# Where q's split halves are transposed in a software-pipelined decoder layer: at the end of their own pass, or in the next one

## The chip, the cores and the metric

One core of one Trainium2 chip runs the whole kernel. The metric is the device time of one execution, in microseconds. Engines are named as in the profile: PE does matrix products and transposes, PEld its weight loads, DVE the vector work, ACT the scalar activations and PSUM copies, POOL the GpSimd work, and SP only issues transfers. Every engine works through its own list of instructions in order; semaphores tie the lists together.

## The reference, cut to what matters

A decoder layer over x of 8 batches of 256 rows of 256 numbers, all in float32:

```python
x = x + retention(layernorm(x))              # (Q K^T * decay) V
x = x + cross_attention(layernorm(x), ctx)   # 16 heads of 16, rotary q and k, causal softmax
x = x + mixture(layernorm(x))                # 8 experts of 1024, top 2, renormalised
...
Q = Q * cos + _rotate_half(Q) * sin
K = K * cos + _rotate_half(K) * sin
scores = jnp.einsum('bhqd,bhkd->bhqk', Q, K) * scale
scores = jnp.where(causal[None, None], -jnp.inf, scores)
attn = jax.nn.softmax(scores, axis=-1)
out = jnp.einsum('bhqk,bhkd->bhqd', attn, V)
```

Where q and k meet, each is held as the sum of two float16 numbers (the rounded value and its remainder).

## The kernel before, in words

The kernel has two parts. The first takes the eight batches through retention, cross-attention and the expert gate; the second runs the experts. The change lies in the first.

**Passes.** `stages` lays the first part out as a pipeline of ten passes. In each, every engine's `body(s1, s2, s3, s0)` issues the work of three batches in an interleaved order written by hand: `s1` is the newest batch (its projections, retention, and rotating q and k), `s2` the one before (scores and exponentials of cross-attention), `s3` the one before that (attention's output, gate, records for the experts). Below, pass 0 has only `s1`, pass 1 has `s1` and `s2`, passes 2 to 7 have all three (2 to 5 are a hardware loop), pass 8 has `s2` and `s3`, pass 9 only `s3`. So `s1` of one pass is `s2` of the next.

**q and k.** For each of q and k: PE multiplies (`rows`, L742), DVE turns the product by the rotary angles in four instructions (`rotate`, L1200 to L1204; the first three read PSUM, after them `k_read` or `q_read` is signalled, after the fourth `k_turned` or `q_turned`), ACT rounds it to float16 in `split` (`round_turned`, L522, signals `k_hi` or `q_hi`), DVE subtracts for the remainder (`remainder`, L1210, signals `k_lo` or `q_lo`), PE transposes the pairs in two steps of eight (`split_pairs`, L779: `kst0`, `kst1`, `qst0`, `qst1`), and ACT copies each step to KS or QS (`copy_pairs`, L529). There is one `turned` and one `split` for both.

**Scores and exponentials.** `s2` has six units of scores (`scores`, L793 and L798), of which DVE takes the maxima (`maximum`, L1223), then six units of shifted scores (L810, L815). For each of these ACT takes the exponential (`exp`, L511), POOL zeroes the future (`mask`, L337), and `weighted_values` (L830) multiplies by the values: `pv0` needs units 0 to 2, `pv1` units 3 to 5. `pv0` and `pv1` are copied out by ACT (L497) and transposed in the next pass (`weighted_rows`, L841); DVE's `attention` (L1230, L1233) divides by the denominators, and PE transposes the result (L851).

**PSUM.** The steps in the list `FIRST` take three banks in turn, in the order of that list. Before a step writes its bank, `unit` makes PE wait until the step three places earlier in the list has been read out (`READ_OUT` names the semaphore: for `k` it is DVE's `k_read`, for `ctxT` and the transposed pairs ACT's copies).

**Filling.** Ahead of the transposes of the third normalisation's input PE runs six products (L728) whose output the transposes then overwrite.

## Time and profile before

| | |
|---|---|
| three runs | 707.92, 707.98 (median), 710.88 us |
| the profiled execution | 708.62 us, its span in the trace 707.1 us |
| PE busy | 612.7 us (87%) |
| DVE busy | 419.3 us (59%) |
| ACT busy | 287.8 us (41%) |
| POOL busy | 225.9 us (32%) |
| mean granted TensorE clock | 0.953 of full speed |

The first part runs to about 356 us of the span, the experts from there to the end. Busy shares are of the whole span; in the first part a pass takes about 36 us. A row of a timeline gives the start, the length, engine and line, what is written from what, how many instructions were merged, and in square brackets how long the engine had stood idle and what ended that.

### The profile page before, as it was taken

The page shows a single profiled execution, that of the slowest core. Times are in us where ns is not written, and L with a number is a line of the kernel's source. Part 1 is how long each engine was busy: PE and PEld are TensorE (multiplying, and loading weights), DVE is VectorE, ACT ScalarE, POOL GpSimd, SP SyncE. Part 2 cuts the span into 40 slices and gives each one's busy share as a digit, 9 for nine tenths or more (in the row PEclk, how much of TensorE's full clock was granted, in tenths as well). Part 3 has the DMA queues.
Part 4 walks back from the last instruction along what each step waited for, and adds up shares of the span by engine and source line. Part 5 has one row for each costly group of instructions (what it writes and reads, how often), then busy time and mean ns, then how long its engine had stood idle before and what let it go on. Part 6 is the DMA issues. An engine that isn't in the chain of part 4 may idle for free.

```text
span 707.1 us, 19286 instructions
## 1 busy us (share of the span) xinstructions
PE 612.7 (87%) x7344; PEld 510.5 (72%) x7345; DVE 419.3 (59%) x817; ACT 287.8 (41%) x346; POOL 225.9 (32%) x270
## 2 busy tenths in 40 slices
PE   4769897989898989775179899999999999999993
PEld 3556675757575757443168899998999999999982
DVE  6376677787778787754724553746547364644340
ACT  2535454545445454534023433425343253522320
POOL 6021335262526262633411123222322323322222
PEclk9979999999999999977579999999999999999997
DMA  8300010101016000001242262434425243221110
GB/s 258 129 0 31 1 46 32 45 24 52 15 40 213 31 16 31 20 29 45 90 158 79 44 190 43 145 90 132 100 38 190 43 141 86 37 33 29 30 28 0
DMA packets 32281, 49.25 MB, mean 70 GB/s; under 512 B 4368, under 2 KB 25744, under 8 KB 32240
## 3 DMA queue, kind: packets, MB, share of 16 engines
q1 hardware_dynamic: 20192, 31.87, 13.2%
q0 software_dynamic: 9296, 14.20, 9.8%
q10 hardware_dynamic: 2752, 2.63, 1.1%
q8 instruction: 26, 0.43, 0.3%
q14 instruction: 15, 0.12, 0.1%
HBM read 36.93 MB, written 12.67 MB: 70 GB/s over the span
## 4 chain that ended last, share of the span: by engine, by line
PE 78%; DVE 7%; ACT 6%; issue 5%; POOL 3%; DMA 1%; DVEq 0%; ACTq 0%; POOLq 0%
PE psum L1026 30%; PE psum L1037 15%; PE psum L742 9%; PE psum L798 2%; PE psum L793 2%; PE psum L751 2%; PE psum L830 2%; ACT QS L529 2%; PE psum L733 2%; PE psum L1008 2%; PE psum L867 1%; PE psum L810 1%; PE psum L815 1%; PE psum L728 1%; ACT wsplit L511 1%
## 5 line engine op out<-in xcount | busy, mean ns | idle before, releaser
L1026 PE MATMUL psum<-v,wsplit 128*128 128x128 f16 x2496 | 146.2, 221 | 2.5 <-issue 2.5
L1026 PEld LDWEIGHTS psum<-v,wsplit 128*128 128x128 f16 x2496 | 143.6, 99 | 4.0 <-issue 3.0
L1424 DVE TENSOR_TENSOR est<-psum,est 128x1024 f32<-128x1024 f32 x39 | 47.7, 1223 | 105.1 <-PE psum L1026 105.0
L459 POOL DMA_INDIRECT out_dram<-x,meta x39 | 67.6, 1732 | 94.7 <-DVE x L1467 83.1
L626 ACT ACTIVATE est<-psum 128x1024 f32<-128x1024 f32 x39 | 39.9, 1023 | 92.7 <-PE psum L1026 92.7
L1037 PE MATMUL psum<-wsplit,KS 128*128 128x256 f16 x624 | 73.7, 275 | 4.5 <-DVE x L1467 2.2
L448 POOL DMA_DIRECT2D xrec<-xs x41 | 23.4, 572 | 161.6 <-issue 153.3
L1026 PE MATMUL psum<-xn,wsplit 128*128 128x128 f16 x1248 | 71.8, 219 | 2.0 <-issue 1.9
L1026 PEld LDWEIGHTS psum<-xn,wsplit 128*128 128x128 f16 x1248 | 70.0, 98 | 4.5 <-issue 4.4
L1037 PEld LDWEIGHTS psum<-wsplit,KS 128*128 128x128 f16 x624 | 60.9, 99 | 13.5 <-issue 6.3
L1282 DVE SCALAR_TENSOR_TENSOR wsplit<-raw_w,wsplit 128x2048 f32 (+1 forms) x24 | 54.3, 2288 | 24.0 <-ACT wsplit L535 19.5
L1223 DVE TENSOR_REDUCE m<-psum 128x4 bf16<-128x1024 f32 (+1 forms) x48 | 58.3, 1217 | 12.7 <-PE psum L798 12.6
L633 ACT ACTIVATE KS<-est 128x1024 f16<-128x1024 f32 x26 | 27.4, 1054 | 61.9 <-DVE est L1424 61.9
L511 ACT ACTIVATE wsplit<-psum 128x1024 f32<-128x1024 f32 x48 | 47.5, 1022 | 9.6 <-PE psum L815 8.7
L337 POOL TENSOR_SCALAR_AFFINE_SELECT wsplit<-wsplit 128x512 f32<-128x512 f32 (+1 forms) x48 | 40.2, 844 | 33.9 <-ACT wsplit L511 33.3
L380 POOL TENSOR_SCALAR ve<-ag 128x2 f32<-128x2 f32 x24 | 9.6, 399 | 129.0 <-DVE ag L1182 129.0
L535 ACT ACTIVATE wsplit<-raw_w 128x2048 f32 (+1 forms) x24 | 45.0, 1905 | 10.7 <-PE psum L1037 8.3
L1428 DVE TENSOR_TENSOR KS<-est,KS 128x1024 f16<-128x1024 f32 x26 | 31.8, 1224 | 23.6 <-ACT KS L633 23.6
L428 POOL DMA_INDIRECT xs<-rec,dest_i x32 | 32.1, 1002 | 26.8 <-DVE dest_i L1275 19.5
L1037 PE MATMUL psum<-wsplit,QS 128*128 128x256 f16 x312 | 36.2, 273 | 1.8 <-DVE x L1467 1.2
L1037 PEld LDWEIGHTS psum<-wsplit,QS 128*128 128x128 f16 x312 | 30.1, 98 | 6.3 <-issue 2.8
L830 PE MATMUL psum<-wsplit,vone 128*32 128x128 f32 (+1 forms) x512 | 25.8, 344 | 9.4 <-POOL wsplit L337 5.3
(216 smaller groups left out, 971.6 us busy)
## 6 DMA issues: line engine op xcount, KB each, us to landing
raw_w<-in_L_ffn_w_dram SPq DMA_DIRECT2D x24, 1024.0 KB, 5.2
xrec<-xs POOLq DMA_DIRECT2D x42, 130.0 KB, 2.4
cin<-in_ctx_dram SPq DMA_DIRECT2D x8, 256.0 KB, 2.8
xin<-in_x_dram SPq DMA_DIRECT2D x8, 256.0 KB, 3.1
out_dram<-x ACTq DMA_DIRECT2D x8, 256.0 KB, 2.1
out_dram<-x,meta POOLq DMA_INDIRECT x39, 3.8
xs<-padrec ACTq DMA_DIRECT2D x4, 130.0 KB, 2.7
xs<-padrec SPq DMA_DIRECT2D x4, 130.0 KB, 3.0
```

Source lines behind the costliest of these rows:

```text
L337: return nc.gpsimd.affine_select(out=t, in_=t, pattern=pattern, compare_op=op, fill=fill, base=base_, channel_multiplier=cm)
L459: pool.indirect_dma_start(out=out_rows, out_offset=bass.IndirectOffsetOnAxis(ap=meta[k % UNROLL][:, 0:1].bitcast(U32), axis=0), in_=yw[k % ...
L511: nc.scalar.activation(dst, src, ACT.Exp, scale=SCALE).then_inc(exp_ready[u], 1)
L535: nc.scalar.activation(dst, raw_w[:, at], ACT.Copy, scale=WSCALE).then_inc(S["up_hi" if part < UP_PARTS else "down_hi"], 1)
L626: nc.scalar.activation(su[:], ring[2 * k % TURNS][:, :], ACT.Silu, scale=1.0 / WSCALE).then_inc(S["su"], 1)
L742: last = nc.tensor.matmul(r[:, j * D:(j + 1) * D], lhs[:, k, j * P:(j + 1) * P], w[:, k, :], start=(k == 0), stop=(k == KB - 1))
L830: last = nc.tensor.matmul(r[o:o + QUAD, i * T + kb * P:(i + 1) * T], vone[bt.par][:, kb * H + 8 * g + hd, :], exps[:, e0:e0 + T - kb * P], ...
L1026: last = nc.tensor.matmul(r[:, f * P:(f + 1) * P], w, rows_[:, kb, :], start=(kb == 0 and n == 0), stop=(kb == KB - 1 and n == 2))
L1037: last = nc.tensor.matmul(ring[3][:, BANK:BANK + D], rows_[:, f, :], w, start=(f == 0 and n == 0), stop=(f == FB - 1 and n == 2))
L1223: V.tensor_reduce(dst, place(f"s{u}", bt.par).rearrange("p (o i k) -> p o i k", o=2, k=nk), AX.X, ALU.max).then_inc(S["m"], 1)
L1282: V.scalar_tensor_tensor(lo, raw_w[:, at], WSCALE, hi, ALU.mult, ALU.subtract).then_inc(S["up_split" if part < UP_PARTS else "down_split"], 1)
L1424: V.tensor_tensor(h[:], ring[(2 * k + 1) % TURNS][:, :], su[:], ALU.mult).then_inc(S["h"], 1)
```

## The change

q's `qst0` and `qst1` of batch `s1` are no longer issued at the end of its own pass but in the next one, where that batch is `s2`: on PE between the products of k and of the values of the new batch. All units of scores come behind the values' product. On ACT the copies to QS move along, behind the copy of the transposed context, and q's rounding moves ahead of the exponential of unit 5. On DVE the rotation of the new k comes first in the pass, ahead of the maxima and of attention's first half. `FIRST` is put in the new order; `LATE` names the two steps that belong to the batch before, and `unit` shifts the batch by one where one of them meets another step.

```diff
-FIRST = ["ctxT", "k", "vc", "xnT", "qT", FREE, "v", "aT", "kst0", "kst1", "oT", "x1nT", "q", "qst0", "qst1"]
+FIRST = ["ctxT", "k", "qst0", "qst1", "vc", "xnT", "qT", "v", "aT", "kst0", "kst1", "oT", "x1nT", "q", FREE]
+
+LATE = ["qst0", "qst1"]
...
# ACT
                 if s1:
                     copy_out("ctxT", s1, flat(ctxT[s1.par][:]), KB * T, "ctxT_sb")
-
+                if s2:
+                    copy_pairs(s2, "qst0", QS)
+                    copy_pairs(s2, "qst1", QS)
+                if s1:
                     act.wait_ge(S["vc_ps"], s1.c)
...
                 if s2:
                     exp(s2, 4)
+                if s1:
+                    round_turned(s1, "q")
                 if s2:
                     exp(s2, 5)
-                if s1:
-                    round_turned(s1, "q")
...
-                if s1:
-                    copy_pairs(s1, "qst0", QS)
-                    copy_pairs(s1, "qst1", QS)
...
# PE, in unit
+                    if (step in LATE) != (held in LATE):
+                        c = c + 1 if step in LATE else c - 1
...
# PE
+                if s3:
+                    weighted_rows(s3, 0)
+                if s1:
+                    pe.wait_ge(S["ctxT_sb"], s1.c)
+                    rows("k", s1, ctxT[s1.par], wmat["wkT"])
+                if s2:
+                    pe.wait_ge(S["q_lo"], s2.c)
+                    split_pairs("qst0", s2)
+                    split_pairs("qst1", s2)
+                if s1:
+                    rows("vc", s1, ctxT[s1.par], wmat["wvT"])
...
-                if s1:
-                    pe.wait_ge(S["q_lo"], s1.c)
-                    split_pairs("qst0", s1)
-                    split_pairs("qst1", s1)
...
# DVE
+                if s1:
+                    if s2:
+
+                        dve.wait_ge(S["q_lo"], s2.c)
+                    rotate(s1, "k")
+                if s3:
+                    attention(s3, 0)
                 if s2:
                     maximum(s2, 0)
-                if s3:
-                    attention(s3, 0)
-                if s1:
-                    rotate(s1, "k")
                 if s2:
                     maximum(s2, 1)
```

ACT at the end of pass 6, before: the exponentials of units 4 and 5 (`wsplit<-psum`), q's rounding (`split<-turned`), the copies of `pv0` and `pv1`, the copies to QS; then pass 7 with the copy of the transposed context.

```order
L511 ACTIVATE wsplit<-psum 128x2x2x256
L511 ACTIVATE wsplit<-psum 128x2x4x128
L522 ACTIVATE split<-turned 128x32x32
L497 ACTIVATE pv_s<-psum 128x512 x2
L529 ACTIVATE QS<-psum 128x1024 x2
L497 ACTIVATE ctxT<-psum 128x512
```

The same place of the change (its lines are numbered two to five higher):

```order
L513 ACTIVATE wsplit<-psum 128x2x2x256
L524 ACTIVATE split<-turned 128x32x32
L513 ACTIVATE wsplit<-psum 128x2x4x128
L499 ACTIVATE pv_s<-psum 128x512 x2
L499 ACTIVATE ctxT<-psum 128x512
L531 ACTIVATE QS<-psum 128x1024 x2
```

q's rounding now stands between the two exponentials, and the copies to QS behind the context's.

PE from the end of pass 5 to the transposes of attention's output in pass 6, before. `wsplit,vone` is `pv1`, `ident_h,split` the pairs' transposes, `KS,QS` with `future,ident_b` a unit of scores, `ident,pv_s` the transposes of `weighted_rows`, `wkT` and `wvT` the products of k and the values:

```order
L830 MATMUL psum<-wsplit,vone 32x128 x4
L779 MATMUL psum<-ident_h,split 128x128 x16
L254 REGISTER_ALU
L254 COMPARE_AND_BRANCH
L733 MATMUL psum<-ident,cin 128x128 x4
L793 MATMUL psum<-KS,QS 128x128 x8
L798 MATMUL psum<-future,ident_b 128x512 x2
L841 MATMUL psum<-ident,pv_s 128x128 x4
L742 MATMUL psum<-wkT,ctxT 128x256 x4
L793 MATMUL psum<-KS,QS 128x128 x8
L798 MATMUL psum<-future,ident_b 128x512 x2
L841 MATMUL psum<-ident,pv_s 128x128 x4
```

The same piece of the change, from the branch of the loop on:

```order
L742 MATMUL psum<-ident,cin 128x128 x4
L850 MATMUL psum<-ident,pv_s 128x128 x4
L751 MATMUL psum<-wkT,ctxT 128x256 x4
L788 MATMUL psum<-ident_h,split 128x128 x16
L751 MATMUL psum<-wvT,ctxT 128x256 x4
L802 MATMUL psum<-KS,QS 128x128 x8
L807 MATMUL psum<-future,ident_b 128x512 x2
L850 MATMUL psum<-ident,pv_s 128x128 x4
L802 MATMUL psum<-KS,QS 128x128 x8
L807 MATMUL psum<-future,ident_b 128x512 x2
L742 MATMUL psum<-ident,xn 128x128 x4
```

The sixteen transposes went from ahead of the context's transposes to behind k's product, and units 0 and 1 of the scores from both sides of that product to behind the values'. In `FIRST` the values' product `vc` now stands three places behind `k`, so PE waits there for DVE's `k_read`; before, it waited for the copy of `qst1` of the batch before.

## Rows read from the trace of the kernel before

**Rows 1.** Who waited for whom, 40 to 325 us: total us, times, longest.

```profile
PE psum L793 <- ACT QS L529: 8.9, 8, 1.8
...
PE psum L779 <- DVE split L1210: 6.5, 2, 4.5
...
PE psum L830 <- POOL wsplit L337: 5.3, 7, 0.9
```

**Rows 2.** ACT timeline, ends of passes 2, 4 and 5: exponentials, q's rounding.

```profile
112.02 1.06 ACT L522 ACTIVATE split<-turned 128x1024 f16<-128x1024 f32 x1 [1.79 <-DVE turned L1204]
...
182.61 1.94 ACT L511 ACTIVATE wsplit<-psum 128x1024 f32<-128x1024 f32 x2 [1.46 <-PE psum L815]
...
217.75 1.94 ACT L511 ACTIVATE wsplit<-psum 128x1024 f32<-128x1024 f32 x2 [0.20 <-PE psum L815]
220.36 1.06 ACT L522 ACTIVATE split<-turned 128x1024 f16<-128x1024 f32 x1 [0.67 <-DVE turned L1204]
```

**Rows 3.** DVE timeline, passes 2 and 4, last of q's turning; POOL timeline, a mask.

```profile
110.47 1.52 DVE L1204 TENSOR_TENSOR turned<-turned,rot 128x512 f32<-128x512 f32 x1
...
183.35 0.69 DVE L1204 TENSOR_TENSOR turned<-turned,rot 128x512 f32<-128x512 f32 x1
...
110.36 1.09 POOL L337 TENSOR_SCALAR_AFFINE_SELECT wsplit<-wsplit 128x1024 f32<-128x1024 f32 x1 [0.28 <-ACT wsplit L511]
```

**Rows 4.** PE timeline, end of pass 4 and start of pass 5.

```profile
186.03 1.51 PE L830 MATMUL psum<-wsplit,vone 128*32 128x256 f32 x32 [0.58 <-POOL wsplit L337]
...
188.37 0.61 PE L733 MATMUL psum<-ident,cin 128*128 128x128 f32 x4
190.31 0.40 PE L793 MATMUL psum<-KS,QS 64*128 64x128 f16 x8 [1.34 <-ACT QS L529]
...
191.52 1.89 PE L742 MATMUL psum<-wkT,ctxT 128*128 128x256 f32 x8
...
197.44 0.63 PE L851 MATMUL psum<-ident,at_rows 128*128 128x128 f32 x4
```

**Rows 5.** DVE timeline, start of pass 5: k's turning, a maximum, attention's division.

```profile
194.39 0.41 DVE L1202 TENSOR_TENSOR rot<-psum,sinT 128x256 f32<-128x256 f32 x1
...
195.45 1.22 DVE L1223 TENSOR_REDUCE m<-psum 128x8 bf16<-128x1024 f32 x1
...
196.86 0.42 DVE L1233 TENSOR_TENSOR at_rows<-psum,rden 128x256 f32<-128x256 f32 x1
```

**Rows 6.** PE and DVE timelines of pass 0.

```profile
15.97 1.89 PE L742 MATMUL psum<-wvT,ctxT 128*128 128x256 f32 x8
18.16 0.66 PE L733 MATMUL psum<-ident,xn 128*128 128x128 f32 x4 [0.29 <-DVE xn L1190]
...
18.95 0.41 DVE L1202 TENSOR_TENSOR rot<-psum,sinT 128x256 f32<-128x256 f32 x1
```

**Rows 7.** PE and DVE timelines, end of pass 0 and start of pass 1.

```profile
44.59 1.89 PE L779 MATMUL psum<-ident_h,split 128*128 128x128 f16 x16 [4.52 <-DVE split L1210]
...
53.79 0.60 PE L733 MATMUL psum<-ident,xn 128*128 128x128 f32 x4
...
45.10 4.48 DVE L1282 SCALAR_TENSOR_TENSOR wsplit<-raw_w,wsplit 128x2048 f16<-128x2048 f32 x2
```

**Rows 8.** PE timeline around three of its long idle stretches, passes 0, 2, 8.

```profile
35.30 0.66 PE L733 MATMUL psum<-ident,xn 128*128 128x128 f32 x4 [2.57 <-DVE xn L1190]
36.64 3.43 PE L742 MATMUL psum<-wqT,xnT 128*128 128x256 f32 x8 [0.69 <-ACT xnT L497]
...
115.23 1.07 PE L779 MATMUL psum<-ident_h,split 128*128 128x128 f16 x16 [2.02 <-DVE split L1210]
...
319.17 2.79 PE L830 MATMUL psum<-wsplit,vone 128*32 128x256 f32 x32 [0.23 <-ACT wsplit L511]
```

**Rows 9.** Stretches of PE: length, busy time, granted clock, DMA share, GB/s.

```profile
36.30:39.50 3.20, 2.86 (x7) 0.50 0.00 0
...
309.30:322.80 13.50, 13.11 (x119) 0.50 0.06 21
```

More of the change, by code:

```diff
@@ L708, in unit @@
                     at = stage.index(step) - size
-                    if at < 0 and (bt.first or stage is THIRD):
+                    if at < 0 and stage is THIRD:
                         break
@@ L714, in unit @@
                     held = stage[at]
+                    if (step in LATE) != (held in LATE):
+                        c = c + 1 if step in LATE else c - 1
+                    if isinstance(c, int) and c > B:
+                        held, c = stage[at - size], B
+                    if isinstance(c, int) and c <= 0:
+                        break
                     if held[0] == "s" and held[1:].isdigit():
@@ L909, in body @@
                     transposes("ctxT", s1, cin[s1.par])
-                if s2:
-                    if s2.first:
-                        pe.wait_ge(S["consts"], 1)
-                    for name in ("kst0_sb", "kst1_sb", "qst0_sb", "qst1_sb"):
-                        pe.wait_ge(S[name], s2.c)
-                    scores(s2, 0)
                 if s3:
@@ L922, in body @@
                 if s2:
-                    scores(s2, 1)
+                    pe.wait_ge(S["q_lo"], s2.c)
[4 more added lines that the diff above has]
+                if s2:
+                    if s2.first:
+                        pe.wait_ge(S["consts"], 1)
+                    for name in ("kst0_sb", "kst1_sb", "qst0_sb", "qst1_sb"):
+                        pe.wait_ge(S[name], s2.c)
+                if s2:
+                    scores(s2, 0)
                 if s3:
                     weighted_rows(s3, 1)
+                if s2:
+                    scores(s2, 1)
                 if s1:
-                    rows("vc", s1, ctxT[s1.par], wmat["wvT"])
                     pe.wait_ge(S["xn"], s1.c)
@@ L1307, in body @@
                     first_expert(2)
+                if s1:
+                    if s2:
+                        dve.wait_ge(S["q_lo"], s2.c)
+                    rotate(s1, "k")
+                if s3:
+                    attention(s3, 0)
                 if s2:
                     maximum(s2, 0)
-                if s3:
-                    attention(s3, 0)
-                if s1:
-                    rotate(s1, "k")
                 if s2:
```

## The prediction, made before the change was run

> **What bounds the kernel now.** I read the page first: PE is busy for 87% of the span, so time lost or won in the first part is time in which PE stands still or runs at its lower clock. The list of waits between 40 and 325 us says where it stands still [rows 1]: 8.9 us in eight waits for the copies to QS ahead of the first unit of scores, 6.5 us in two waits for q's remainder ahead of the transposes, and 5.3 us in seven waits of `pv1` for POOL's last mask. Then the timelines of PE, ACT, DVE and POOL around the end of a pass. Pass 4 ends as follows [rows 2, 4]: the exponentials of units 4 and 5 run from 182.61 to 184.55, the mask of unit 5 comes after, `pv1` starts at 186.03, then q's transposes, the context's transposes at 188.37, and PE idles 1.34 us until the scores start at 190.31. So the end of a pass hangs on the chain exponential 5, mask 5, `pv1`, copies, scores. The change takes the last link out of this chain and touches the first one.
>
> **Part A: the exponential of unit 5 now stands behind q's rounding.** The rounding can't start before DVE has turned q. In pass 4 that is at 183.35 + 0.69 = 184.04 [rows 3], when exponential 4 is already over. The rounding takes 1.06, so it ends at 185.13, and exponential 5 ends about 0.92 later (half of the 1.94 that the pair of them takes), at 186.05 in place of 184.55: 1.5 us late. Behind it on ACT stand the copies of `pv0` and `pv1`; who waits for it are POOL's mask 5 and through that `pv1`, for which PE has nothing else to do. Passes 1 and 7 look the same (1.5 and 1.6). In passes 2, 3, 5 and 6 DVE is later with q: the rounding had to wait for it even behind exponential 5, 0.67 us in pass 5 [rows 2], and alike in 3 and 6. There exponential 5 ends at 220.36 + 1.06 + 0.92 = 222.34 in place of 217.75 + 1.94 = 219.69, which is 2.65 late. Pass 2 had the longest wait, 1.79, and would give 3.75; but 0.8 of it is an addition that took 1.52 in place of 0.69 while mask 5 ran beside it [rows 3], and mask 5 now comes later, so I take 2.9. Sum: 3 x 1.5 + 0.1 + 3 x 2.65 + 2.9 = **15.4 us** later. Bounds: 10.5 if DVE were never late (seven times 1.5), 16.2 with pass 2 as it stood.
>
> **Part B: the start of passes 2 to 7.** Counted from the start of `pv1`. Before: the transposes of attention's output, from which on both orders are alike, start at 197.44 - 186.03 = 11.4 [rows 4]. Now: `pv1` 1.51, then the context's transposes, 0.61 [rows 4], which end near 2.05; ACT copies them, half as many columns as an exponential, for which I put 0.6 (an estimate from rows 2); PE does the first half of `weighted_rows` meanwhile and waits 0.3; k's product runs from 2.7 to 4.6 (1.89) [rows 4]. q's sixteen transposes run until 5.4 (1.07 [rows 8], the first of them beside the product's end). Then the values' product must wait for `k_read`: k's product ended at 191.52 + 1.89 = 193.41 and DVE had read it at 194.39 + 0.41 = 194.80, 1.4 later [rows 4, 5], so 6.0; PE idles 0.6. The product is issued by 7.8. The copies to QS (two like the pair of exponentials, 1.94 [rows 2], from 5.0) are ready at 7.0, so the scores no longer wait for them: this wait of 1.34 is gone. Unit 0 and a half of `weighted_rows` take 191.52 - 190.31 = 1.2 [rows 4], unit 1 then ends at 9.95. DVE's maximum takes 1.2 and attention's division 0.65 (196.86 + 0.42 less the maximum's end near 196.65) [rows 5]; unit 1's maximum starts at 9.97 and the division is done at 11.85. The transposes of attention's output wait for it and start at 11.95, with PE idle about 0.9 behind unit 2. So the 1.34 come back as three waits of 0.3, 0.6 and 0.9, 0.5 us more than before. Five passes give 2.7. Pass 3 loses the wait of 2.02 for q's remainder [rows 8], which now lies under k's product, and gains the 0.5: -1.5. Together **+1.2 us**, bounds -2 and +4, as each of the six sums rests on some ten links of which none is known better than 0.1.
>
> **Part C: pass 0.** Here too the values' product must wait for `k_read`. It started at 15.97 and now starts when DVE has read k, at 18.95 + 0.41 = 19.36, since DVE first normalises x. It takes 1.89, the last 0.15 beside what follows, so the transposes of xn behind it start at 21.1 in place of 18.16 [rows 6]: **+3.0 us**, and everything in pass 0 hangs on them.
>
> **Part D: pass 1.** PE waited 4.52 us for q's remainder [rows 7]. Now context and k's product go ahead of that wait, which is a gain in itself; but the values' product needs `k_read`, and DVE turns k only after the remainder, the normalisation and two weight remainders of 4.48 us together [rows 7]. The remainder came just before 44.59 and now comes 3.0 later; with 0.6 for the normalisation (up to 45.10), 4.48, and 1.4 for reading k as in part B the values' product starts at 54.0, unit 0 1.75 later, and two units later still, at 57.3, the transposes of xn in place of 53.79: 3.5, of which 3.0 are part C's. **+0.5 us.** Bounds 0 and 1.5.
>
> **Pass 8** has no k; the transposes and both copies still stand ahead of its scores (the last of the eight waits of rows 1, up to 1.8). I take it as 0; half a microsecond is to be had, as attention's first half is done early.
>
> **Part E: the clock.** PE's new waits are long. Before `pv1` it idled 0.58 in pass 4; with part A's lateness that becomes 2.1 to 2.2 in passes 1, 4 and 7 and 3.5 to 3.6 in passes 2, 3, 5 and 6. Pass 0 idles 3.3 ahead of the values' product, pass 1 nearly 4. After an idle stretch of 2.57 the granted clock fell to 0.50, 1.2 GHz in place of 2.4, and the product of q took 3.43 [rows 8, 9] where the same kind takes 1.89; after 4.52 the sixteen transposes took 1.89 [rows 7] in place of 1.07; after 2.02 they ran at full speed [rows 8]. So the 2.1s should mostly be safe and the 3.5s not. `pv1` at the lower clock takes 2.79 [rows 8, 9] in place of 1.51: 1.3 a time. The fall doesn't come at once (the transposes at 35.30, right behind the idle, still took 0.66), so I take half of the full price in the four passes, 2.6, and half of 1.5 for pass 0's values' product, 0.75. In pass 1 I take 2.3, what the slow rows from 44.59 on cost before: 0.8 at the transposes, the rest on the context, scores and k. **+5.6 us**, bounds 0 and 14 (full price at seven ends of pass, 9, and 5 in passes 0 and 1).
>
> The Trainium skill ("TensorE: Matmul & The Clock Gate", section "HAM oscillation — how this bites in real kernels") says that a wait between bursts of products brings PE back to half rate and that a loop can pay this again in every round. By that rule the end of each long pass would pay in full, and the time would be that of the second rival below.
>
> **The sum.** 15.4 + 1.2 + 3.0 + 0.5 + 5.6 = 25.7. On the profiled execution's 708.6 that is 734.3; the median of the runs is 0.6 below that execution, so **734 us** in round figures. The experts' part is only shifted.
>
> **The rivals.**
> First, the clock holds: all of part E falls away, since idle stretches of up to 2.02 left the clock alone and the new ones are broken by `pv1` and the transposes: 708.6 + 20.1 = 728.7, so 728.
> Second, the clock falls at each long wait and PE pays in full: 708.6 + 20.1 + 9 + 4 = 742. For it, that both stretches named above from 2.57 on were followed by the lower clock.
> Third, ACT isn't what `pv1` waits for: if DVE turned q before exponential 4 ends, q's rounding would fit between the two at no more than its own 1.06. It would need q 0.5 us earlier in pass 4 and 2.5 in pass 5. Then 708.6 + 7 x 1 + 1.2 + 3.5 + 2 = 722. Against it: q's product and its turning are issued where they were, so DVE gets to them no sooner.
> Fourth, on the other side: the new waits are covered and the old ones go. The place is the start of a pass and the price 8.9 + 6.5 = 15.4 us [rows 1], giving 693. It decides whether exponential 5 is on time at `pv1`: that needs q turned before 183.5 in pass 4, where the trace shows 184.04 [rows 3], and k read before PE comes to the values' product. Half of that gain would already make the kernel faster. The rows speak against both.
> That the change doesn't do what it says can be excluded: the order of instructions shows it.
>
> **How the numbers follow.** The forecast, with part of the clock lost, 0.5; clock holds, 0.2; clock lost throughout, 0.14; third rival, 0.07; fourth, 0.05; no change to speak of, because errors of parts A and B cancel, 0.04. The likeliest is 734. A range from 722 to 743 leaves out the last two cases and some of the edges of the others, about 0.15; below, it reaches to part A's lower bound with the clock held (708.6 + 10.5 + 4.7 is 724, less 2 for part B), above to the second rival. A difference of 0.5%, 3.5 us, is about what can be told from no change here. Faster 0.06, same 0.04, slower 0.90.
>
> **What would show it.** Part A: in the list of waits, `pv1` waits for the mask of unit 5 (or ACT's exponential) some 20 us in seven waits in place of 5.3, and ACT idles ahead of q's rounding in every pass. Part B: the wait for ACT's QS copy is gone but in pass 8; in its place the values' product waits for DVE's turning of k, and L851's transposes for attention's division. Part C: the transposes of xn in pass 0 start near 21.1. Part D: the values' product of pass 1 starts near 54. Part E: stretches at 0.50 behind the ends of the long passes. I would be wrong if ACT took exponential 5 on time, if DVE came to q earlier because PE comes later, or if the clock's behaviour differs from these few stretches.

## The result, and the profile after

| | median | lowest to highest | runs |
|---|---|---|---|
| before | 707.95 us | 706.11 to 711.87 | 6 |
| the change | 740.32 us | 732.6 to 741.99 | 6 |

The ratio is 1.0422, with a 95% interval of 1.0393 to 1.0452. That is some 30 us slower; the two medians lie 32.4 us apart. The execution first traced was the fastest of the six (732.6 us, span 731.0). Two more traces of the same kernel (e11 and e12 below) took 743.23 and 740.34 us; the latter stands for the median.

**The waits**, 40 to 350 us of the first trace of the change (total us, times, longest), which answer to [rows 1]:

```profile
PE psum L839 <- POOL wsplit L339: 21.5, 7, 3.7
...
PE psum L860 <- DVE at_rows L1244: 7.0, 7, 1.3
...
PE psum L751 <- DVE rot L1213: 5.3, 7, 1.6
...
PE psum L802 <- ACT QS L531: 1.8, 1, 1.8
```

`pv1` (L839) waits 21.5 us in all for the mask where it waited 5.3; the wait for QS is left only in pass 8. The values' product waits for k's turning (L751 for `rot`) and the transposes of attention's output (L860) for the division, as forecast.

**ACT, DVE and POOL at the end of pass 4,** which answer to [rows 2, 3]. ACT's timeline has both exponentials with q's rounding between them:

```profile
194.76 1.02 ACT L513 ACTIVATE wsplit<-psum 128x1024 f32<-128x1024 f32 x1 [0.20 <-PE psum L824]
...
197.50 1.06 ACT L524 ACTIVATE split<-turned 128x1024 f16<-128x1024 f32 x1 [1.71 <-DVE turned L1215]
...
198.46 1.01 ACT L513 ACTIVATE wsplit<-psum 128x1024 f32<-128x1024 f32 x1
```

DVE's and POOL's have the last step of the gate's ranking, the statistics of the next batch, the last of q's turning, and mask 5:

```profile
194.16 0.16 DVE L1266 TENSOR_TENSOR dl<-lw 128x2 f32<-128x2 f32 x1
...
194.26 0.75 DVE L1187 BATCH_NORM_STATS2 st<-xin 128x6 f32<-128x256 f32 x2
...
196.77 0.69 DVE L1215 TENSOR_TENSOR turned<-turned,rot 128x512 f32<-128x512 f32 x1
...
199.59 1.17 POOL L339 TENSOR_SCALAR_AFFINE_SELECT wsplit<-wsplit 128x1024 f32<-128x1024 f32 x1 [3.05 <-ACT wsplit L513]
```

Exponential 4 is over at 195.78. ACT then stands idle for 1.71 us, until DVE has turned q at 197.46; the rounding ends at 198.56 and exponential 5 at 199.47. DVE comes late because the statistics of the next batch (L1187) stand ahead of q's turning.

**PE at the start of pass 6** (at full clock, as in pass 2), which answers to [rows 4]:

```profile
241.15 1.51 PE L839 MATMUL psum<-wsplit,vone 128*32 128x256 f32 x32 [3.29 <-POOL wsplit L339]
...
243.93 1.99 PE L751 MATMUL psum<-wkT,ctxT 128*128 128x256 f32 x8 [0.25 <-ACT ctxT L499]
...
247.44 1.99 PE L751 MATMUL psum<-wvT,ctxT 128*128 128x256 f32 x8 [0.62 <-DVE rot L1213]
...
249.37 0.40 PE L802 MATMUL psum<-KS,QS 64*128 64x128 f16 x8
...
253.64 0.63 PE L860 MATMUL psum<-ident,at_rows 128*128 128x128 f32 x4 [0.94 <-DVE at_rows L1244]
```

The three new waits are 0.25, 0.62 and 0.94 us, forecast as 0.3, 0.6 and 0.9. But from `pv1` to the transposes it is 253.64 - 241.15 = 12.49 us and not 11.95.

**PE behind the ends of passes 1 to 7** (length, busy time, granted clock, DMA share, GB/s), which answers to [rows 9]:

```profile
81.00:84.00 3.00, 2.75 (x42) 1.00 0.01 3
...
120.20:123.20 3.00, 3.00 (x35) 0.51 0.00 0
...
161.00:164.00 3.00, 3.00 (x33) 0.50 0.00 0
...
202.00:205.00 3.00, 3.00 (x25) 0.50 0.00 0
...
241.50:244.50 3.00, 2.75 (x43) 1.00 0.00 0
...
280.50:283.50 3.00, 3.00 (x35) 0.50 0.00 0
...
319.50:322.50 3.00, 2.95 (x52) 1.00 0.00 0
```

Behind waits of 2.31 and 2.27 us (passes 1 and 7) the clock stayed at 1.00, 2.4 GHz. Behind 3.66, 3.29, 3.42 and 3.26 us (passes 2, 3, 4, 6) it was at 0.50, 1.2 GHz; behind 3.29 in pass 5 it held. The length alone doesn't decide it, as e3 and e10 below show.

**Passes 0 and 1.** PE in the first trace, which answers to [rows 6, 7]:

```profile
14.32 3.46 PE L751 MATMUL psum<-wkT,ctxT 128*128 128x256 f32 x8 [0.69 <-ACT ctxT L499]
...
19.42 1.99 PE L751 MATMUL psum<-wvT,ctxT 128*128 128x256 f32 x8 [1.64 <-DVE rot L1213]
...
21.25 0.60 PE L742 MATMUL psum<-ident,xn 128*128 128x128 f32 x4
...
45.79 3.78 PE L751 MATMUL psum<-wkT,ctxT 128*128 128x256 f32 x8 [3.64 <-ACT ctxT L499]
...
52.88 1.99 PE L751 MATMUL psum<-wvT,ctxT 128*128 128x256 f32 x8 [1.60 <-DVE rot L1213]
...
56.45 0.60 PE L742 MATMUL psum<-ident,xn 128*128 128x128 f32 x4
```

The same in e11, 10.6 us longer:

```profile
13.86 1.99 PE L751 MATMUL psum<-wkT,ctxT 128*128 128x256 f32 x8 [0.69 <-ACT ctxT L499]
...
19.41 3.78 PE L751 MATMUL psum<-wvT,ctxT 128*128 128x256 f32 x8 [3.56 <-DVE rot L1213]
...
22.99 1.06 PE L742 MATMUL psum<-ident,xn 128*128 128x128 f32 x4
...
63.35 0.60 PE L742 MATMUL psum<-ident,xn 128*128 128x128 f32 x4
```

The values' product of pass 0 starts where the forecast put it, 19.36, in both. What differs is what PE did before. In the first trace k's product took 3.46 us, so PE then idled only 1.64; in e11 it took 1.99 and PE idled 3.56. The stretch of PE behind it in the first trace:

```profile
19.40:23.00 3.60, 2.84 (x16) 1.00 0.79 262
```

and in e11:

```profile
19.40:30.00 10.60, 9.21 (x26) 0.50 0.24 81
```

So here a slower product went with the faster pass: the idle stretch was shorter, and the clock held behind it. Other traces point the same way. In e4, which turns k earlier, PE idles 1.45 us there and the clock holds; in e1, e2, e5, e6, e10 and e12, where pass 0 starts in the order of the change, it idles 2.82 to 4.14 us, and the granted clock from 19.4 to 23 us is 0.50 to 0.60. (In e2 it was low before that stretch already, 0.61 over k's product.) That the idle stretch decides is argued from these traces. Why k's product was slow in the first trace isn't settled: the granted clock of that stretch reads 1.00.

**Where the time is lost.** The marks are the first transposes of attention's output in passes 2 and 7, and the first transposes of the experts (356.22 before; 382.10 in the first trace, 387.63 in e12, 392.74 in e11). Before:

```profile
87.97 0.63 PE L851 MATMUL psum<-ident,at_rows 128*128 128x128 f32 x4
...
268.35 0.63 PE L851 MATMUL psum<-ident,at_rows 128*128 128x128 f32 x4
```

In the first trace:

```profile
93.23 0.63 PE L860 MATMUL psum<-ident,at_rows 128*128 128x128 f32 x4 [0.95 <-DVE at_rows L1244]
...
294.08 0.63 PE L860 MATMUL psum<-ident,at_rows 128*128 128x128 f32 x4 [0.94 <-DVE at_rows L1244]
```

and in e12:

```profile
98.16 0.63 PE L860 MATMUL psum<-ident,at_rows 128*128 128x128 f32 x4 [0.94 <-DVE at_rows L1244]
...
299.08 0.63 PE L860 MATMUL psum<-ident,at_rows 128*128 128x128 f32 x4 [0.95 <-DVE at_rows L1244]
```

| us more than before | forecast | first trace (732.6) | e12 (740.3) | e11 (743.2) |
|---|---|---|---|---|
| up to pass 2 | 8.6 | 5.3 | 10.2 | 12.2 |
| pass 2 to pass 7 | 15.6 | 20.5 | 20.5 | 20.0 |
| pass 7 to the experts | 1.6 | 0.2 | 0.7 | 4.3 |
| the experts | 0 | -2.0 | 0.3 | -1.9 |
| span | 25.7 | 23.9 | 31.7 | 34.6 |

The first trace comes near the forecast's sum, but not by its parts: the loop lost five more, and the start and the experts gave it back.

### The profile page after: what moved, and what is told of

It is laid out like the page before. It is cut to its first block, busy times and chain, and to the rows that moved or that the text cites. A ratio compares the mean times of both kernels' runs of the same rounds, so it can differ in the third digit from the quotient of the medians.

```text
span 731.0 us, 19295 instructions
## 1 busy us (share of the span) xinstructions
PE 618.6 (85%) x7344; PEld 513.6 (70%) x7345; DVE 423.4 (58%) x817; ACT 290.1 (40%) x346; POOL 223.6 (31%) x270
## 3 DMA queue, kind: packets, MB, share of 16 engines
q1 hardware_dynamic: 20192, 31.87, 12.8%
## 4 chain that ended last, share of the span: by engine, by line
PE 69%; DVE 16%; issue 6%; ACT 4%; POOL 3%; DMA 1%; DVEq 0%; POOLq 0%; ACTq 0%
PE psum L1037 29%; PE psum L1048 14%; PE psum L751 8%; PE psum L839 2%; PE psum L807 2%; PE psum L760 2%; PE psum L802 2%; DVE st L1187 1%; PE psum L1019 1%; PE psum L876 1%; DVE turned L1211 1%; DVE xn L1201 1%; PE psum L742 1%; ACT wsplit L513 1%; PE psum L788 1%
## 5 line engine op out<-in xcount | busy, mean ns | idle before, releaser
L461 POOL DMA_INDIRECT out_dram<-x,meta x39 | 72.1, 1848 | 86.3 <-DVE x L1481 75.1
L1293 DVE SCALAR_TENSOR_TENSOR wsplit<-raw_w,wsplit 128x2048 f32 (+1 forms) x24 | 54.3, 2288 | 23.9 <-ACT wsplit L537 19.3
L382 POOL TENSOR_SCALAR ve<-ag 128x2 f32<-128x2 f32 x24 | 7.2, 300 | 152.2 <-DVE ag L1193 152.2
L839 PE MATMUL psum<-wsplit,vone 128*32 128x128 f32 (+1 forms) x512 | 29.7, 381 | 25.6 <-POOL wsplit L339 21.5
L537 ACT ACTIVATE wsplit<-raw_w 128x2048 f32 (+1 forms) x24 | 45.0, 1906 | 10.6 <-PE psum L1048 8.2
L839 PEld LDWEIGHTS psum<-wsplit,vone 128*32 128x32 f32 x512 | 19.0, 124 | 33.4 <-issue 30.4
```

What stands on the lines that cost most here:

```text
L461: pool.indirect_dma_start(out=out_rows, out_offset=bass.IndirectOffsetOnAxis(ap=meta[k % UNROLL][:, 0:1].bitcast(U32), axis=0), in_=yw[k % ...
L537: nc.scalar.activation(dst, raw_w[:, at], ACT.Copy, scale=WSCALE).then_inc(S["up_hi" if part < UP_PARTS else "down_hi"], 1)
L839: last = nc.tensor.matmul(r[o:o + QUAD, i * T + kb * P:(i + 1) * T], vone[bt.par][:, kb * H + 8 * g + hd, :], exps[:, e0:e0 + T - kb * P], ...
L1293: V.scalar_tensor_tensor(lo, raw_w[:, at], WSCALE, hi, ALU.mult, ALU.subtract).then_inc(S["up_split" if part < UP_PARTS else "down_split"], 1)
```

## The experiments

The runs were timed in three groups, in which the median of before was 708.59 us (e1 to e4), 707.25 (e5 to e8) and 710.72 (e9 to e12). So a difference of a few us from the change's 740.32 is given by the ratios too.

**e1: the change with exponential 5 back ahead of q's rounding.**

```diff
-                if s1:
-                    round_turned(s1, "q")
                 if s2:
                     exp(s2, 5)
+                if s1:
+                    round_turned(s1, "q")
```

> The change with the exponential of unit 5 put back ahead of q's rounding on ACT; all else as changed. Theory (parts A and E: the 16 us of pv1's waits, and most of the clock lost behind them, come from this one swap): pv1's seven waits fall from 21.5 us back to about 5, no stretch at 1.2 GHz at the ends of passes, and the time is 708 + 3.0 + 0.5 + 1.2 + 2 = 713 to 717. Rival (the loss lies at the start of the passes, in the waits for k and for attention, and the swap only moves where PE stands): 728 or more. Second rival (q's rounding and so q's remainder come too late for the transposes behind k's product): a new wait ahead of these transposes, 720 or more.

728.85 us (728.59 to 730.87), ratio 1.0294 [1.0256, 1.0331]: 11.5 less than the change (9 by the ratios), half or less of what the theory wanted. The waits of its trace (40 to 350 us):

```profile
PE psum L839 <- POOL wsplit L339: 5.5, 7, 1.1
...
PE psum L742 <- DVE base L1283: 5.6, 4, 3.1
```

`pv1`'s wait is back at 5.5, so all 16 us of its growth came from the swap. But a wait is uncovered that no trace so far had shown: PE now stands at the context's transposes (L742) until DVE has written `base`, the experts' running row counts, which it brings up to date at the end of each pass. Before, q's transposes stood in that place, and in the change the long wait of `pv1`; neither list has a wait for `base`. The theory of one cause with one price falls: with exponential 5 late, `pv1`'s wait stood in for the cover that the move had taken away.

**e3: before with that swap alone.**

```diff
-                if s2:
-                    exp(s2, 5)
                 if s1:
                     round_turned(s1, "q")
                 if s2:
+                    exp(s2, 5)
+                if s2:
```

> The kernel before with one part of the change alone: on ACT the exponential of unit 5 stands behind q's rounding. Theory (part A is this swap and needs nothing else): pv1's seven waits grow by some 16 us, stretches at 1.2 GHz appear behind them, and the time is 724 to 734. Rival (the swap costs only together with the new order on PE, since before PE had q's transposes to wait for anyway and q's remainder now comes earlier): under 716.

724.25 us (723.31 to 725.44), ratio 1.0221 [1.0184, 1.0258]: some 16 us slower than before. In its trace `pv1` waits as long as in the change, and QS as long as before:

```profile
PE psum L830 <- POOL wsplit L337: 21.4, 7, 3.6
...
PE psum L793 <- ACT QS L529: 8.7, 8, 1.8
```

Pass 2 to pass 7 takes 193.2 us, 12.8 more than before, and the five waits in it grew by 12.8 as well. That the two agree so well is partly chance: the 2.0 us of waiting for q's remainder are gone too, and the granted clock, over 3 us from `pv1`'s start, is 0.54, 0.68 and 0.51 in passes 2 to 4. Part A is shown by itself, near its forecast price. The clock stayed at 1.00 behind the waits of 3.29 and 3.26 us in passes 5 and 6, and read 0.64 behind one of 2.31 in pass 1. (e1's and e3's losses, 20 and 16 us, add up to more than the change's: `base` is waited for only without the swap.)

**e2: the change with twelve products, whose result nothing reads, ahead of `pv1` in passes 1 to 7.**

```diff
+                if s1 and s2:
+                    pe.wait_ge(S["x1"], s1.c)
+                    for _ in range(12):
+                        nc.tensor.matmul(banks[2], ident_b[:], future[:].unsqueeze(1).broadcast_to([P, BANK // P, P]), start=True, stop=True)
                 if s2:
                     weighted_values(s2, 1)
```

> The change, with twelve products of 128x512 (about 2.6 us at full speed) into a free PSUM bank on PE ahead of pv1, in passes 1 to 7; their result is used nowhere. They lie in the idle stretch of 2.3 to 3.7 us. Theory (part E, the lower clock follows from PE standing still there): no stretch at 1.2 GHz at the ends of passes, and the time comes down from 740 to 727 to 731 although PE does more, with little spread between runs. Rival (the difference between the 732 and the 742 runs lies elsewhere, in pass 0 and 1 or among the experts): 737 to 742, spread as before.

736.45 us (731.69 to 739.71), ratio 1.0407 [1.0362, 1.0452]: 4 less by the medians, 1 by the ratios, just below the rival's range, and the intervals overlap. The trace says more. Behind the ends of passes 2 and 4:

```profile
125.10:128.10 3.00, 2.75 (x20) 1.00 0.00 0
...
203.40:206.40 3.00, 2.75 (x20) 1.00 0.00 0
```

The clock holds, and pass 2 to pass 7 takes 195.35 us in place of 200.85. These 5.5 us are what the falls of the clock cost in the loop. Ahead of pass 2 this trace lost 3.6 (its mark is at 96.84 in place of 93.23).

**e7: e2 with such products in passes 0 and 1 too,** 16 ahead of k's product in pass 1 and 7 ahead of the values' product in both.

```diff
+                    if s2 and not s3:
+                        for _ in range(16):
+                            nc.tensor.matmul(banks[3], ident_b[:], future[:].unsqueeze(1).broadcast_to([P, BANK // P, P]), start=True, stop=True)
                     rows("k", s1, ctxT[s1.par], wmat["wkT"])
...
+                    if not s3:
+                        pe.wait_ge(S["consts"], 1)
+                        for _ in range(7):
+                            nc.tensor.matmul(banks[3], ident_b[:], future[:].unsqueeze(1).broadcast_to([P, BANK // P, P]), start=True, stop=True)
                     rows("vc", s1, ctxT[s1.par], wmat["wvT"])
```

> The kernel of e2 (twelve products that nobody uses ahead of each pv1), with such products also in passes 0 and 1: seven ahead of the values' product, sixteen ahead of k's product in pass 1. Theory (the rest of the lost clock, and the spread between runs, come from the waits of passes 0 and 1): no stretch at 1.2 GHz before pass 8, a granted clock above 0.95 in all runs, and a median of 727 to 731, in place of the 736 of e2. Rival (the spread comes from pass 8 on): 734 to 739 and a spread of 6 us or more as before.

734.93 us (732.54 to 736.84), ratio 1.0379 [1.0338, 1.0421]. The median moves by 1.5, to the rival's figure. The spread is 4.3 us in place of 8.0, but with four runs each that shows little. Passes 0 and 1 aren't shorter (pass 2's mark at 96.78, in e2 at 96.84). The clock held through pass 0, but from 40 to 44 us, behind a wait for the normalised x, it is at 0.50, so the theory wasn't met in pass 1; and there the sixteen products ran past the context's copy, which landed at 47.44, so that k's product started only at 48.38.

**e4: the change with k turned earlier on DVE in passes 0 and 1:** ahead of the first normalisation in pass 0, ahead of the weights' remainders in pass 1.

```diff
                         rows_statistics(s1)
+                        rotate(s1, "k")
                     normalise("ln1", s1, xin[p1], ag[p1], rs[p1], [xn[p1]], "xn")
-                if s2 and s2.first:
-                    first_expert(1)
-                    first_expert(2)
...
+                if s2 and s2.first:
+                    first_expert(1)
                 if s1:
                     rotate(s1, "q")
...
+                if s2 and s2.first:
+                    first_expert(2)
```

> The change, with k's rotation on DVE ahead of x's normalisation in pass 0, and in pass 1 the two weight remainders of 4.5 us moved from ahead of k's rotation to the end of the pass (one ahead of q's rotation, one behind its remainder). Theory (parts C and D are DVE being busy with something else when k is ready): the values' product starts up to 2 us earlier in pass 0 and the transposes of xn in pass 1 start some 3 us earlier, pass 1 no longer waits 1.6 us ahead of it; the time falls by 3 to 5 us against the change (735 to 737 if the clock behaves alike). Rival (these waits are covered by others, or the remainders cost as much where they now stand): within 1.5 us of the change.

733.15 us (730.38 to 737.13), ratio 1.0364 [1.0318, 1.0409]: 7 less by the medians, 4 by the ratios, about as expected; the interval just meets that of the change. The trace is of its fastest run and has pass 2's mark at 91.06; the change's fastest has it at 93.23, e12 at 98.16. The transposes of xn start at 19.22 in pass 0 and 52.70 in pass 1, in place of 21.25 and 56.45, and the values' product of pass 1 no longer waits for k's turning. So DVE's order in passes 0 and 1 makes a part of the loss there.

**e10: the change with q's turning ahead of the next batch's statistics on DVE.**

```diff
-                if s0:
-                    rows_statistics(s0)
...
                     rotate(s1, "q")
+                if s0:
+                    rows_statistics(s0)
```

> The change, with one edit: on DVE the turning of q stands ahead of the statistics of the next batch's first normalisation, behind which it is in the change. Theory (in passes 2, 3, 5 and 6 the exponential of unit 5 is late by more than the 1.5 us of the rounding itself, because DVE comes to q late): the seven waits ahead of the second product by the values sum to 16 to 18 us in place of 21.5, and the time is 3 to 5 us less than the change's, 735 to 737. Rival (DVE is late with q because PE is late with its product, so the order on DVE gives nothing, or the statistics are late next at the start of the following pass): the waits stay at 20 to 22 and the time at 739 to 742.

734.13 us (732.73 to 742.97), ratio 1.0326 [1.0274, 1.0378]: 6 less by the medians, 7 by the ratios. DVE's timeline in its trace, at the end of the same pass:

```profile
202.70 0.16 DVE L1266 TENSOR_TENSOR dl<-lw 128x2 f32<-128x2 f32 x1
...
202.78 0.68 DVE L1211 TENSOR_TENSOR turned<-psum,cosT 128x512 f32<-128x512 f32 x1
```

Its list of waits has for `pv1`:

```profile
PE psum L839 <- POOL wsplit L339: 15.9, 7, 2.3
```

q's turning follows at once, and 5.6 us of the 21.5 are gone. What is left, 10.6 more than before, is seven times the 1.5 that part A gave to a pass in which DVE isn't late. So the lateness of DVE that part A put on top is real, and it came from where the statistics stand. Pass 2 to pass 7 takes 194.82 us, 6.0 less than in the change. (The trace is of its slowest run, with pass 2's mark at 104.49: what that run lost lies in passes 0 and 1.)

The trace shows something else. All seven waits of `pv1` are now 2.27 to 2.31 us long, and yet the granted clock, over 3 us from `pv1`'s start, is 0.72, 0.50, 0.72, 0.50 and 0.69 in passes 2 to 5 and 7; in pass 5 the product takes the price of the lower clock:

```profile
247.52 2.79 PE L839 MATMUL psum<-wsplit,vone 128*32 128x256 f32 x32 [2.27 <-POOL wsplit L339]
```

So a wait of 2.3 isn't safe, as it was in passes 1 and 7 of the change. What decides it is open.

**e6: the change with attention's second half ahead of the second maximum on DVE.**

```diff
-                if s2:
-                    maximum(s2, 1)
                 if s3:
                     attention(s3, 1)
+                if s2:
+                    maximum(s2, 1)
```

> The change, with one exchange on DVE: attention's second half ahead of the maximum of unit 1, as their inputs stand on PE. Theory (part B: 0.9 us ahead of the transposes of attention's output in each of passes 2 to 7 is this order): PE's seven waits ahead of L860 fall from 7.0 us to under 2, the unit of scores behind does not wait, and the time falls by 4 to 6 us against the change. Rival (maximum 1 is late instead and units 3 or 4 of the scores wait for it): under 2 us.

733.86 us (731.02 to 735.63), ratio 1.0369 [1.0326, 1.0411]: 6.5 less by the medians, 4 by the ratios, about as expected. The wait of L860 for the division is gone from the list of waits, and pass 2 to pass 7 takes 194.8 us, 6.1 less. Where the clock held (pass 6) it is 11.38 us from `pv1` to L860 in place of 12.49, so the waits of 0.94 and a little more are gone, 5.5 in five passes. The clock fell no less often: over 3 us from `pv1`'s start it is 0.69, 0.50, 0.71, 0.50 and 1.00 in passes 2 to 6.

**e5: e1 with the next batch's context transposes and k's product ahead of the wait for `base`.**

```diff
                     weighted_values(s2, 1)
+                if s0:
+                    k_rows(s0)
```

(`k_rows` is the two steps that stood at the start of the pass.)

> The kernel of e1 (exponential of unit 5 ahead of q's rounding), with the context's transposes and k's product of the next batch issued on PE ahead of the wait for base instead of behind it. Theory (what was left in e1 is the wait for base at the end of a pass, some 8 us, that q's transposes covered before): that wait vanishes from the list, and the time falls by 6 to 10 us against e1, to 719 to 723. Rival (base is late by more than PE can now do ahead of it, or the wait turns up at weighted_rows): less than 3 us.

726.89 us (721.71 to 729.43), ratio 1.0255 [1.0198, 1.0313]: only 2 less than e1 by the median, 3 by the ratios, about the rival's figure. In the trace the waits for `base` are gone from the loop and pass 2 to pass 7 takes 186.7 us in place of 192.4, so the cover works; but pass 2's mark is at 99.43 in place of 94.95. In this trace the loop's gain was lost again in passes 0 and 1; the unchanged code of e11 and e12 differs as much there from the first trace, so that this needn't come from the edit.

**e8: the change with e1, e5, e4 and e6 together,** and q's transposes ahead of the first half of `weighted_rows`.

```diff
+                if s2:
+                    exp(s2, 5)
+                if s1:
+                    round_turned(s1, "q")
...
                     split_pairs("qst1", s2)
+                if s3:
+                    weighted_rows(s3, 0)
...
+                if s0:
+                    k_rows(s0)
...
+                if s3:
+                    attention(s3, 1)
+                if s2:
+                    maximum(s2, 1)
```

> What the runs so far point to, in one kernel: the change with the exponential of unit 5 ahead of q's rounding; the next batch's context and k's product ahead of the wait for base, and the first half of weighted_rows behind q's transposes; attention's second half ahead of the maximum of unit 1; k's rotation early in passes 0 and 1 with the weight remainders moved to the end of pass 1. Theory (each wait of parts A to D has its own cause, and with these gone the wait for the QS copies, 8.9 us, and part of the 6.5 us for q's remainder are won): 699 to 705, faster than both kernels. Rival (the start of a pass is bound by DVE's rotation and maxima whatever the order): 706 to 715.

707.91 us (704.11 to 711.0, ten runs), ratio 0.9998 [0.9968, 1.0029]: the same as before. PE at the start of a pass in the loop:

```profile
188.28 1.99 PE L751 MATMUL psum<-wkT,ctxT 128*128 128x256 f32 x8 [0.69 <-ACT ctxT L499]
...
191.79 1.99 PE L751 MATMUL psum<-wvT,ctxT 128*128 128x256 f32 x8 [0.18 <-DVE rot L1216]
...
196.88 0.60 PE L860 MATMUL psum<-ident,at_rows 128*128 128x128 f32 x4
```

The wait of L860 is gone, that of the values' product is 0.18, and that of k's product for the context's copy has grown to 0.69, since nothing lies between them now. Pass 2 to pass 7 takes 177.75 us against 180.38: the loop is 2.6 faster than before. Pass 2's mark (89.92) gives back 2.0, and pass 8 another 1.0.

**e9: e8 with the values' product of pass 0 behind the transposes of the first expert's weights, and q's transposes of the last batch at the end of pass 7.**

```diff
                     last.then_inc(S["g_in_ps"], 1)
+                rows("vc", bt, ctxT[bt.par], wmat["wvT"])
...
                     k_rows(s0)
+                elif s1:
+                    q_pairs(s1)
```

> The combination that stood at the time of before (e8), with two of its moves changed: in pass 0 the values' product comes only behind the first expert's weight transposes, so that nothing in that pass waits for k's turning, and at the end of pass 7 q's transposes go ahead of the wait for the records' base, which leaves pass 8 only the scores. In e8's trace the loop took 177.75 us from pass 2 to pass 7 against 180.38 of before, and 2.0 us were lost in passes 0 and 1 and 2.7 in pass 8. Theory (the start and the end of the pipeline are all that still costs): both come back for the most part, 702 to 704 us, faster than before by 0.5 to 0.8%, with the transposes of attention's output of pass 2 at 88 in place of 89.9 and the experts' first transposes at 352 to 354 in place of 356.8. Rival (what is taken out of pass 0 comes back as a lower clock or a wait in pass 1): 706 to 710, the same as before.

710.75 us (707.55 to 715.15, twelve runs) against 710.72 for before beside it, ratio 1.0001 [0.9974, 1.0028]: the rival. Pass 8 gained (from pass 7's mark to its own 30.9 us against 33.8 in e8), but pass 2 to pass 7 took 179.82, 2.1 more than in e8's trace, for which no cause is shown, and passes 0 and 1 didn't gain (pass 2's mark at 91.07):

```profile
18.14 1.12 PE L746 MATMUL psum<-ident,xn 128*128 128x128 f32 x4 [2.93 <-DVE xn L1213]
...
21.71 3.21 PE L755 MATMUL psum<-wvT,ctxT 128*128 128x256 f32 x8
...
46.02 3.78 PE L755 MATMUL psum<-wkT,ctxT 128*128 128x256 f32 x8 [3.63 <-ACT ctxT L499]
```

The wait moved: in place of k's turning it is now the normalised x that PE waits for (2.93 us), the values' product takes 3.21 behind it, and k's product in pass 1 still waits 3.63. No version beat before.

**e11 and e12: the change again, as it is.** No edit; for further traces.

> The changed kernel once more, as it is, for a second trace of it. The traced execution was its fastest (732.6 us, clock 0.955), the other five took 736.5 to 742 at a clock of 0.934 to 0.946. Theory (the spread arises in passes 0 and 1, where the traces of the kernels near it differ in when the clock falls): a run near 740 has the transposes of attention's output of pass 2 at 97 to 100 us of the span in place of 93.2, and the six passes from there to pass 7 again at 200 to 201. Rival (it arises at the ends of passes 2 to 7, where the clock falls behind the long waits in some and not in others): pass 2 again near 93, and passes 2 to 7 take 205 to 208.

> The same kernel a third time, with the same two readings: at 97 to 100 us for pass 2 with 200 to 201 for passes 2 to 7, or near 93 with 205 to 208, if this run too is near 740; near 93 and 200 to 201 if it is near 733.

743.23 and 740.34 us. Pass 2's mark is at 100.13 and 98.16, and pass 2 to pass 7 takes 200.39 and 200.92 us, against 200.85 in the first trace. So the theory holds: the loop costs the same in all three traces, and the spread arises in passes 0 and 1, to which e11 adds 4 us behind pass 7.

## Why the prediction was right, and where its sizes were off

The direction, the range and the main mechanism held: the end of a pass hung on exponential 5, and the change delayed it (e3). The forecast was 6 us short of the median; the loop's part of the clock and part B fell short by 3.2 us each, and pass 1 went otherwise than forecast. Point by point, with e12 for the usual run:

**Part A, 15.4: right.** `pv1`'s waits grew by 21.5 - 5.3 = 16.2, and e3 gives some 16 for the swap alone. One entry was off: pass 4 was taken as 1.5, for a pass in which DVE isn't late, and its wait grew by 3.42 - 0.58 = 2.84. In the trace of before PE had run at the lower clock just ahead of that end:

```profile
176.10:179.50 3.40, 3.40 (x14) 0.50 0.08 28
```

That gave DVE time to catch up, so this pass wasn't typical (argued from the row). This slow stretch isn't in the change's pass 4. It was worth about 1.5 us: pass 4's mark to pass 5's is 36.66 us before, where the passes beside it take 35.57 and 35.50, and its `pv1` waited some 0.4 less than theirs.

**Part B, +1.2: too small, 4.4.** Every wait came as forecast, but from `pv1` to L860 it is 12.49 us, 1.09 more than before and not 0.54. Three tenths came in up to the values' product, one at it and one behind: the values' product starts at 6.29 in place of 6.0, unit 0 at 8.22 in place of 7.8, and from there 4.27 in place of 4.15. Five passes make 5.4, and pass 3 gives back 1.0. All errors lay on one side; the likely reason, not shown, is that each link was put at the length that its row shows, with no time between two. The bound of 4 was just passed.

**Parts C and D, 3.0 and 0.5, with their clock 3.05:** together 6.55 up to the transposes of xn in pass 1, at 53.79 before. They are at 56.45 in the first trace, 61.4 in e12 and 63.35 in e11: 2.7, 7.6 and 9.6 more. Pass 0's wait is exact (19.42 for 19.36). In pass 1 part D has a step wrong: k's product doesn't go ahead freely, since ACT copies the context only behind q's rounding, which waits for DVE:

```profile
44.20 1.06 ACT L524 ACTIVATE split<-turned 128x1024 f16<-128x1024 f32 x1 [2.73 <-DVE turned L1215]
...
45.16 0.58 ACT L499 ACTIVATE ctxT<-psum 128x512 f32<-128x512 f32 x1
```

PE waits 3.64 us for this copy; the wait for k's turning behind it is shorter for it, 1.60, and the values' product starts at 52.88 (56.18 in e12), so that it comes near the forecast's 54.0 by another way.

**Part E, 5.6: too small, and its rule failed.** Half the full price was taken for each fall of the clock in the loop, 2.6 in all. Measured from `pv1` to L860, passes 3, 4, 5 and 7, which follow the four falls, take 13.93, 14.02, 13.69 and 14.10 us in place of 12.49: 5.8. e2 gives 5.5 for the same. That the 2.1s would be safe and the 3.5s not was right for six of the change's seven waits, and so in part luck: e10 and e3 have falls behind waits of 2.3, and e3 two waits of 3.3 without one. The Trainium skill ("TensorE: Matmul & The Clock Gate", section "HAM oscillation — how this bites in real kernels") says that a loop can pay in every round for a wait between bursts (there a wait for DMA); in the first trace that holds for four of the five rounds with a wait over 3 us and for neither with one of 2.3.

**The sum for e12:** 16.2 - 1.5 (pass 4's slow stretch in before) + 4.4 + 7.6 + 5.8 = 32.5. Of the 1.7 by which pass 7's wait grew only 1.0 is found behind it, so 0.7 is given back; the trace has 31.7. (7.6 is e12's loss in passes 0 and 1; 16.2, 4.4 and 5.8 are read from the first trace, whose loop takes as long.)

**The rivals.** The clock didn't hold (728), and its falls cost more than the forecast took, so the median lies nearer to the second rival (742) than to the forecast. That isn't evidence for this rival: it has 9 us for seven ends of a pass, of which four paid, 5.8 together, and the rest of the excess came from part B and passes 0 and 1. DVE came no sooner to q (722). That rival's condition was misread for pass 5: by [rows 2] exponential 4 ended near 218.7 and q was turned by 220.36, so q was needed 1.6 us earlier and not 2.5. The covered waits did go, QS's but for pass 8 and both of q_lo's (693), but came back at three other places.

**My first theory after the result fell too.** I put some 25 of the 32 us down to the swap and expected 713 to 717 without it; e1 gave 729, because the wait for `base` lay hidden under what was moved, and because part B and passes 0 and 1 cost more than that sum had for them.

## What to carry to other kernels

When a step is moved out of the end of a round, list what it covered there: here q's transposes lay over a wait for `base` that no list of waits showed. A chain of ten links added up from busy rows comes out short, by half a microsecond here; take the full length between two marks in a row of the same form where there is one. And where a kernel's runs spread by more than 1%, one trace is one case: mark the stages and trace it again before the parts of a sum are read from it.

## What the runs showed of the hardware

The length of a wait alone doesn't tell whether TensorE's clock falls. Ahead of the same products, waits of 2.27 us left the granted clock at 1.00 in the change and were followed by 0.50 in e10; waits of 3.29 us were followed by 0.50 in pass 3 of the change and by 1.00 in pass 5. A slower product can go with a faster pass: in pass 0 k's product at 3.46 us in place of 1.99 left PE idle for 1.64 us in place of 3.56, the granted clock stayed at 1.00 behind it in place of 0.50, and the transposes of xn in pass 1 came 6.9 us earlier (two traces of one program; the step from the idle stretch to the clock is argued). Unread products in an idle stretch held the clock through the loop in e2, which took 5.5 us less in its trace, though the waits they lay in didn't get shorter.
